# Three input tiles loaded into a spare buffer and copied into their slots by GpSimd

## The chip, the cores and the metric
One core of one Trainium2 chip. The metric is the device time of one execution in microseconds (us), the median of several runs.

## The reference
The input x is 2048 x 64 x 128 in float32. For every batch the Gram matrix of its 64 rows is formed, and the part above the diagonal (2016 numbers) is written out.

```python
gram = jnp.einsum('bfd,bgd->bfg', x, x)
return gram[:, _IU, _JU]      # _IU, _JU = np.triu_indices(64, k=1)
```

## The kernel before
The batches are worked in 64 units of 32, and four units make one of 16 groups. SyncE loads a unit (1 MB) into one of four slots of `x_sb`; unit k goes to slot k % 4, so its load waits until unit k - 4 has been transposed. TensorE transposes the unit, ScalarE moves it from PSUM to `xt_sb`, TensorE forms the products of it two units later, and VectorE moves them to `gram_sb` and, once for a group, transposes them into `square`. GpSimd then packs the rows of the triangles into `rows`, which has eight slots. ScalarE issues the stores of the first nine groups between its moves; SyncE issues the others when all loads have been issued. TensorE's program is a loop whose body is four units.

Of the kernel before, what the change touches and what calls it, by code (L numbers as in the profile page):

```python
def build(nc, x, out):
# [6 lines left out]
    P = 128  # L8
    BLK = 32
    B, F, D = x.shape  # L10
# [8 lines left out]
    FPP = 16  # L19
    UB = P * FPP // F  # L20
    M = UB // Q
    GU = BLK // M
# [5 lines left out]
    STEPS = 2  # L28
# [10 lines left out]
    XS, XTS, GS, QS = 4, 2, 4, 2  # L39
# [6 lines left out]
    TURNS = GROUPS // BG  # L46


    PBODY = XS
    AHEAD = 2  # L50
    PTURNS = UNITS // PBODY
    N = 512
    assert AHEAD == XTS and GU % XS == GU % XTS == PBODY % XS == PBODY % XTS == PARTS * PBODY % GS == GP % GS == 0
    assert UNITS == PTURNS * PBODY and GROUPS == TURNS * BG

# [23 lines left out]
    def place(half, i):  # L79
        return sum(F - 1 - r for r in range(half * HF + i))  # L80

    x_units = x.rearrange("(s q u m) (g t) d -> s u (m g) q (t d)", q=Q, u=GU, m=M, t=FPP)
    out_groups = out.rearrange("(s p) n -> s p n", p=P)

    with ExitStack() as ctx:
        def sb(name, shape):
            return ctx.enter_context(nc.sbuf_tensor(name, shape, fp32))

        def sem(name):
            return ctx.enter_context(nc.semaphore(name))  # L90

        x_sb = sb("x_sb", [P, XS, FPP * D])
        xt_sb = sb("xt_sb", [P, XTS, UB * F])
        gram_sb = sb("gram_sb", [P, 2, J, BLK])
        square = sb("square", [P, QS, SQ])
# [7 lines left out]
        zeroed = sem("zeroed")  # L103
        padded = sem("padded")
        loaded = [sem(f"loaded{s}") for s in range(XS)]
        begun = sem("begun")
        transposed = sem("transposed")

# [25 lines left out]
        def store(eng, done, n, begin, end):  # L134
            eng.dma_start(out_groups[n, :, begin:end], rows[:, n % RS, begin:end]).then_inc(done, 16)

        def rows_free(eng, n):

            if n >= RS:
                eng.wait_ge(stored[n % RS], n // RS * 16)  # L140

        def pack(eng, copy, done, before, n, pieces):

            for m, (half, i, count) in enumerate(pieces):
                same = [l for l in range(m) if pieces[l][0] == half]
                if same:

                    eng.wait_ge(done, before + same[-1] + 1)
                width = F - 1 - half * HF - i
                start = n % QS * SQ + (half * F + i + 1) * HF + i  # L150
                src = bass.AP(square[:, :, :].tensor, start, [[QS * SQ, P], [HF + 1, count], [HF, width]])
                at = place(half, i)
                dst = rows[:, n % RS, at:at + count * width].rearrange("p (r j) -> p r j", r=count)
                copy(dst, src).then_inc(done, 1)  # L154

        @block.gpsimd
        def _(pool):
            nc.gpsimd.memset(ident[:, :], 0.0).then_inc(ident_zeroed, 1)  # L158
            pool.wait_ge(ident_zeroed, 1)
            nc.gpsimd.affine_select(out=ident[:, :], in_=ident[:, :], compare_op=ALU.not_equal, fill=1.0,  # L160
                                    base=0, pattern=[[-1, P]], channel_multiplier=1).then_inc(ident_ready, 1)

            pool.wait_ge(padded, 1)
            for n in range(GROUPS - 1):
                pool.wait_ge(swapped, n + 1)
                rows_free(pool, n)
                pack(pool, nc.gpsimd.tensor_copy, packed, n * NP, n, MIXED)

            n = GROUPS - 1
            pool.wait_ge(swapped_low, 1)  # L170
            rows_free(pool, n)
            pack(pool, nc.gpsimd.tensor_copy, packed_last, 0, n, LOW_A)
            pool.wait_ge(swapped, GROUPS)
            pack(pool, nc.gpsimd.tensor_copy, packed_last, len(LOW_A), n, UP_C)

        @block.sync
        def _(sp):
            for n in range(GROUPS):
                for k in range(GU):
                    if n * GU + k >= XS:  # L180
                        sp.wait_ge(transposed, 2 * STEPS * (n * GU + k - XS + 1))
                    sp.dma_start(x_sb[:, k % XS, :], x_units[n, k]).then_inc(loaded[k % XS], 16)
            for n in range(len(STORE_AT), GROUPS - 1):
                sp.wait_ge(packed, (n + 1) * NP)
                store(sp, stored[n % RS], n, 0, NOUT)


            n = GROUPS - 1
            sp.wait_ge(packed_last, len(LOW_A))
            sp.wait_ge(packed_low, len(LOW_B))  # L190
            store(sp, stored_last, n, N0, NOUT)
            sp.wait_ge(packed_first, len(UP_A))
            store(sp, stored_last, n, 0, place(0, UC1))
            sp.wait_ge(packed_last, len(LOW_A) + len(UP_C))
            store(sp, stored_last, n, place(0, UC2), N0)
            for s in range(RS):
                sp.wait_ge(stored[s], 16 * len(range(s, n, RS)))
            sp.wait_ge(stored_last, 64)

        @block.tensor  # L200
        def _(pe):
            def transpose_unit(turn, k):
                pe.wait_ge(loaded[k % XS], 16 * (turn * (PBODY // XS) + k // XS + 1))
                for n in range(STEPS):

                    pe.wait_ge(moved, 2 * (STEPS * (turn * PBODY + k + AHEAD - 1) + n) + 2)
                    pe.sem_inc(begun, 1)
                    for t in range(TB):
                        c = (n * TB + t) * D
                        for half in range(2):  # L210
                            p0 = half * HP
                            last = nc.tensor.transpose(xt_ps[:, n, half, t, :], x_sb[p0:p0 + HP, k % XS, c:c + D],  # L212
                                                       ident[p0:p0 + HP, p0:p0 + HP])
                            if t == TB - 1:
                                last.then_inc(transposed, 1)

            def gram_unit(turn, k):

                pe.wait_ge(moved, 2 * STEPS * (turn * PBODY + k + 1 + AHEAD))
                for part in range(PARTS):  # L220
# [112 lines left out]
```

## Time and profile before

| what | before |
|---|---|
| time, median of 3 runs (lowest to highest) | 224.99 us (224.33 to 225.85) |
| the profiled execution: its own time, its span | 224.9 us, 223.0 us |
| TensorE: matmuls, weight loads | 186.0 us, 177.1 us busy |
| VectorE, ScalarE, GpSimd | 127.4, 136.3, 121.4 us busy |
| DMA | 83.82 MB, mean 376 GB/s |
| DMA of instructions, two queues | 16 packets, 0.18 MB |

The span runs from the first to the last event of the execution that was profiled. TensorE and the DMA engines are both busy through most of it, so the share of busy time alone does not say which of them a stage waits for.

### The profile page before, as it was taken

What the parts mean: (1) busy time and instruction counts of PE and PEld (TensorE: products, weight loads), DVE (VectorE), ACT (ScalarE), POOL (GpSimd) and SP (SyncE); (2) the same over time, 40 slices, a digit from 0 to 9 for tenths busy, and PEclk for the clock granted to TensorE, in tenths of its full rate; (3) what the DMA queues carried; (4) which work ended last, traced back from release to release, by engine and by line L of the source; (5) the groups of instructions that cost most, each with busy time, mean ns of one, the idle gap of its engine ahead of it and who ended that gap; (6) DMA issues with size and microseconds to landing.
All of it is one profiled execution on the core that took longest, in us unless ns stands there. A gap on an engine that the chain in (4) does not pass through costs nothing. (4 is left out here: it accounts for less than half of the span.)

```text
span 223.0 us, 22801 instructions
## 1 busy us (share of the span) xinstructions
PE 186.0 (83%) x10496; PEld 177.1 (79%) x10496; DVE 127.4 (57%) x157; ACT 136.3 (61%) x271; POOL 121.4 (54%) x515
## 2 busy tenths in 40 slices
PE   4639999999999999999999799979696996959200
PEld 4528899998999999998999799979695995959200
DVE  6001366666567676666676567664749265483182
ACT  0533377777777777777777677757575674737051
POOL 1000008585857676858576856767491926729041
PEclk9985799999999999999999999999999999999755
DMA  6992699999999999999999999999999999999935
GB/s 228 420 413 79 215 378 373 385 389 386 426 425 413 407 428 422 422 419 423 408 386 407 426 388 389 406 423 424 424 391 401 403 377 418 362 367 422 420 148 192
DMA packets 11968, 83.82 MB, mean 376 GB/s; under 512 B 1328, under 2 KB 1712, under 8 KB 3760
## 3 DMA queue, kind: packets, MB, share of 16 engines
q1 hardware_dynamic: 10512, 74.13, 83.1%
q10 hardware_dynamic: 1440, 9.50, 10.7%
q8 instruction: 7, 0.11, 0.2%
q14 instruction: 9, 0.07, 0.1%
HBM read 67.11 MB, written 16.52 MB: 375 GB/s over the span
## 5 line engine op out<-in xcount | busy, mean ns | idle before, releaser
L154 POOL COPY rows<-square 128x78 f32<-128x78 f32 (+32 forms) x509 | 120.7, 302 | 96.6 <-DVE square L292 95.8
L255 ACT COPY xt_sb<-xt_ps 128x512 f32<-128x512 f32 x256 | 131.5, 600 | 68.0 <-PE xt_ps L212 68.0
L229 PE MATMUL gram_ps<-xt_sb 128*32 128x64 f32 (+1 forms) x8448 | 113.5, 212 | 11.9 <-issue 9.6
L229 PEld LDWEIGHTS gram_ps<-xt_sb 128*32 128x32 f32 x8448 | 105.6, 113 | 16.9 <-issue 12.3
L286 DVE COPY gram_sb<-gram_ps 128x384 f32<-128x384 f32 x128 | 68.5, 550 | 87.9 <-PE gram_ps L229 83.8
L212 PE MATMUL xt_ps<-ident,x_sb 64*128 64x64 f32 x2048 | 79.7, 228 | 14.4 <-DMA x_sb<-x 13.4
L212 PEld LDWEIGHTS xt_ps<-ident,x_sb 64*128 64x128 f32 x2048 | 71.5, 141 | 18.2 <-issue 15.4
L292 DVE STREAM_TRANSPOSE square<-gram_sb 128x3072 f32<-128x3072 f32 (+2 forms) x17 | 54.1, 3188 | 1.7
L154 ACT COPY rows<-square 128x32 f32<-128x32 f32 (+13 forms) x14 | 3.5, 258 | 8.8 <-issue 8.4
L277 DVE MEMSET xt_sb<- 128x1024 f32 x4 | 3.6, 912 | 1.5 <-PEq L326 1.0
L255 ACT ACT_TABLE_LOAD x1 | 1.3, 1283 | 5.1 <-PE gram_ps L229 5.1
L154 DVE COPY rows<-square 128x126 f32<-128x126 f32 (+6 forms) x7 | 2.2, 310 | 0.3
L160 POOL TENSOR_SCALAR_AFFINE_SELECT ident<-ident 128x128 f32<-128x128 f32 x1 | 0.3, 294 | 0.2 <-POOL ident L158 0.2
L158 POOL MEMSET ident<- 128x128 f32 x1 | 0.2, 205 | 0.3 <-POOLq L326 0.3
L326 POOL MEMSET const-float32-0.0<- 128x1 f32 x1 | 0.1, 99 | 0.2 <-issue 0.2
L279 DVE MEMSET square<- 128x64 f32 x1 | 0.1, 112 | 0.0
L326 POOL MEMSET const-bfloat16-1.0<- 128x1 bf16 x1 | 0.1, 102 | 0.0
L326 POOL MEMSET const-uint8-127<- 128x1 uint8 x1 | 0.1, 102 | 0.0
L326 POOL MEMSET const-float32-1.0<- 128x1 f32 x1 | 0.1, 99 | 0.0
## 6 DMA issues: line engine op xcount, KB each, us to landing
x_sb<-x SPq DMA_DIRECT2D x64, 1024.0 KB, 8.2
out<-rows ACTq DMA_DIRECT2D x9, 1008.0 KB, 9.8
out<-rows SPq DMA_DIRECT2D x6, 1008.0 KB, 17.9
out<-rows SPq DMA_DIRECT2D x1, 370.5 KB, 2.7
out<-rows SPq DMA_DIRECT2D x1, 248.0 KB, 3.1
out<-rows ACTq DMA_DIRECT2D x1, 207.0 KB, 2.6
out<-rows SPq DMA_DIRECT2D x1, 182.5 KB, 3.3
```

Of the source, the lines that this page charges most:

```text
L154: copy(dst, src).then_inc(done, 1)
L158: nc.gpsimd.memset(ident[:, :], 0.0).then_inc(ident_zeroed, 1)
L160: nc.gpsimd.affine_select(out=ident[:, :], in_=ident[:, :], compare_op=ALU.not_equal, fill=1.0, base=0, pattern=[[-1, P]], channel_multipl ...
L212: last = nc.tensor.transpose(xt_ps[:, n, half, t, :], x_sb[p0:p0 + HP, k % XS, c:c + D], ident[p0:p0 + HP, p0:p0 + HP])
L229: last = nc.tensor.matmul(products(n)[q * BLK:(q + 1) * BLK, j0:j0 + F - i0, m], xt_sb[:, k % XTS, c + i0:c + i0 + HF], xt_sb[:, k % XTS, ...
L255: nc.scalar.copy(dst[:, n, half, :, :, :], src).then_inc(moved, 1)
L277: nc.vector.memset(of_part(k, part), 0.0).then_inc(zeroed, 1)
L279: nc.vector.memset(square[:, :, J * HF:SQ], 0.0).then_inc(padded, 1)
L286: nc.vector.tensor_copy(gram_sb[:, g, :, k * MP:(k + 1) * MP], products(k)).then_inc(evicted, 1)
L292: nc.vector.transpose(square[:, g, j0 * HF:j1 * HF].rearrange("p (j i) -> p j i", j=j1 - j0), gram_sb[:, g, j0:j1, :]).then_inc(done, 1)
L326: nc = bacc.Bacc("TRN2", target_bir_lowering=False, num_devices=1)
```

## The change
A spare buffer with room for three units is added, and a semaphore for each of its rooms. SyncE issues the loads of units 6, 7 and 8 into it without a wait. GpSimd, ahead of its first packing, copies each of them into the slot of `x_sb` when the unit that was in that slot has been transposed, and signals the slot's own semaphore.

```diff
+    EARLY = range(6, 9)
...
+        spare = sb("spare", [P, len(EARLY), FPP * D])
...
+        loaded_early = [sem(f"loaded_early{s}") for s in range(len(EARLY))]
...
+            for n, k in enumerate(EARLY):
+                pool.wait_ge(loaded_early[n], 16)
+                pool.wait_ge(transposed, 2 * STEPS * (k - XS + 1))
+                nc.gpsimd.tensor_copy(x_sb[:, k % XS, :], spare[:, n, :]).then_inc(loaded[k % XS], 16)
+
             pool.wait_ge(padded, 1)
             for n in range(GROUPS - 1):
...
                 for k in range(GU):
+                    if n * GU + k in EARLY:
+                        e = EARLY.index(n * GU + k)
+                        sp.dma_start(spare[:, e, :], x_units[n, k]).then_inc(loaded_early[e], 16)
+                        continue
                     if n * GU + k >= XS:
                         sp.wait_ge(transposed, 2 * STEPS * (n * GU + k - XS + 1))
                     sp.dma_start(x_sb[:, k % XS, :], x_units[n, k]).then_inc(loaded[k % XS], 16)
```

## Rows read from the trace of the kernel before

**Rows 1.** Busy time by stretch: the engines with (instructions), TensorE's clock, DMA share, GB/s.
```profile
12.00:16.00 4.00, 0.23 (x19) 0.07 (x9) 0.00 (x0) 1.37 (x3) 0.00 (x0) 0.88 0.98 401
...
20.00:24.00 4.00, 3.53 (x130) 3.28 (x134) 0.56 (x1) 1.79 (x4) 0.00 (x0) 0.50 0.41 129
...
60.00:100.00 40.00, 40.00 (x2353) 38.39 (x2341) 27.08 (x32) 29.92 (x59) 27.69 (x120) 1.00 1.01 419
```

**Rows 2.** Timeline of TensorE: start, length, what, [idle before <- what ended it].
```profile
16.11 2.45 PE L229 MATMUL gram_ps<-xt_sb 128*32 128x64 f32 x107 [3.88 <-issue]
...
20.18 1.00 PE L212 MATMUL xt_ps<-ident,x_sb 64*128 64x64 f32 x13 [0.36 <-issue]
...
23.96 0.54 PE L229 MATMUL gram_ps<-xt_sb 128*32 128x64 f32 x15 [0.29 <-issue]
...
30.21 1.21 PE L212 MATMUL xt_ps<-ident,x_sb 64*128 64x64 f32 x32
...
102.93 1.21 PE L212 MATMUL xt_ps<-ident,x_sb 64*128 64x64 f32 x32 [0.43 <-DMA x_sb<-x]
```

## The prediction

> Where the change acts, from 18 to 32 us, the kernel is bound by TensorE and not by its loads. The DMA engines have a lull there, share 0.41 from 20 to 24 us, while TensorE is at half clock [rows 1]. The change puts three loads of 1 MB into this lull; at the 419 GB/s of the saturated stretch each is about 2.5 us of transfer [rows 1].
>
> That takes away no wait of TensorE: after its start it waits for a load again only at 102.93 us [rows 2]. Nor do the loads get ahead for long. Load 9 still needs the slot of unit 5, transposed from 30.21 us [rows 2], so the DMA engines now go idle from about 26 to 31 us instead. By 31.4 us the kernel before had moved 8.9 MB, about 8.5 loads, against 9 then: a gain of half a load, about 1.3 us. GpSimd's copies lie before its first packing, at 34.5 us, and are off the path.
>
> What it adds: on its first pass through the loop TensorE stops where nothing but issue is shown. I read this as its program being fetched by the same DMA engines. With those full (share 0.98) the stop was 3.88 us; in the lull two were 0.36 and 0.29 us [rows 1, 2]. The three loads now fall on these two. If each grows to between 1.5 and 3.9 us, TensorE loses 2.3 to 7.2 us, and all later loads wait for its transposes; as the second stop is partly past the traffic, I take 4.3 us. The sum is 225.0 + 4.3 - 1.3 = 228.0 us.
>
> The strongest way to the other side: the fetches are not delayed and the roughly 6 us of idle DMA are mostly filled in a kernel that is DMA-bound later, which gives 220 us.
>
> I predict 228.0 us, range 223.0 to 231.5; chances: faster by over 1% 0.17, within 1% 0.31, slower by over 1% 0.52.

## The result, and the profile after

The changed kernel is slower by about 2%. Ratios in this document leave out executions in a slower state of the chip, which the medians include, so a ratio can differ by some tenths of a per cent from the quotient of two medians.

| | before | after |
|---|---|---|
| time, median (lowest to highest) | 225.41 us (224.33 to 225.85) | 230.13 us (229.72 to 231.01) |
| ratio, 95% interval | | 1.0204, 1.0154 to 1.0254 |
| span of the profiled execution | 223.0 us | 227.8 us |
| data moved, mean rate | 83.82 MB, 376 GB/s | 83.82 MB, 368 GB/s |

The same stretches of the changed kernel as in [rows 1], and two behind them (columns as there):

```profile
12.00:16.00 4.00, 0.83 (x35) 0.61 (x32) 0.00 (x0) 2.00 (x4) 0.00 (x0) 1.00 1.03 414
20.00:24.00 4.00, 1.39 (x37) 1.27 (x41) 0.00 (x0) 0.63 (x2) 0.21 (x1) 0.50 1.02 422
24.00:28.00 4.00, 2.34 (x117) 2.20 (x110) 0.56 (x1) 0.63 (x2) 1.68 (x1) 0.50 0.37 152
28.00:32.00 4.00, 4.00 (x175) 3.82 (x166) 1.05 (x2) 2.06 (x4) 1.60 (x1) 0.62 0.00 0
32.00:36.00 4.00, 3.99 (x209) 3.73 (x198) 2.17 (x5) 2.47 (x5) 2.20 (x2) 1.00 0.00 0
60.00:100.00 40.00, 39.13 (x2270) 37.44 (x2259) 26.40 (x34) 28.76 (x56) 27.75 (x116) 1.00 1.01 405
```

The lull from 20 to 24 us is full now (share 1.02 against 0.41), and the DMA engines stand still from 28 to 36 us instead (0.00). TensorE does less in the stretch that was filled: 1.39 us of matmuls against 3.53 us.

TensorE's timeline of the changed kernel, where it answers to [rows 2]. The last row is its first wait for a load after the start-up:

```profile
16.38 1.66 PE L243 MATMUL gram_ps<-xt_sb 128*32 128x64 f32 x107 [3.54 <-issue]
...
22.61 1.00 PE L226 MATMUL xt_ps<-ident,x_sb 64*128 64x64 f32 x13 [3.32 <-issue]
...
27.76 0.55 PE L243 MATMUL gram_ps<-xt_sb 128*32 128x64 f32 x15 [1.66 <-issue]
...
34.84 1.22 PE L226 MATMUL xt_ps<-ident,x_sb 64*128 64x64 f32 x32
...
85.90 1.22 PE L226 MATMUL xt_ps<-ident,x_sb 64*128 64x64 f32 x32 [0.86 <-DMA x_sb<-x]
```

TensorE comes back from its second stop at 16.38 us, before at 16.11. The third and the fourth stop, which were 0.36 and 0.29 us, are 3.32 and 1.66 us. The transposes of unit 5, from 30.21 us before, begin at 34.84 us: 4.63 us later, of a span that grew by 4.8 us.

What the stops wait for can be read from the trace's list of single DMA transfers. It holds five instruction transfers of 16,384 bytes in the first 50 us, on one queue, then none until 208.59 us (before) and 214.03 us (after) while the loop is run over and over, and TensorE comes back from each of its four stops shortly after one of them (us from the start of the span; the fifth ends no stop):

```
            before                            after
   transfer        TensorE resumes    transfer        TensorE resumes
    7.39 - 8.34     9.62               7.81 - 8.73    10.12
   13.62 - 14.62   16.11              14.04 - 15.05   16.38
   17.79 - 18.75   20.18              20.37 - 21.33   22.61
   21.49 - 22.52   23.96              25.41 - 26.41   27.76
```

In all eight cases TensorE resumes 1.28 to 1.49 us after the transfer has ended. So I read the stop as a wait for the next 16 KB of TensorE's program. The transfer itself takes about 1 us in both kernels; what has changed is when it starts: 2.58 us later for the third and 3.92 us later for the fourth. The Trainium skill, page "Runtime: NRT & Kernel Launch", section "Instruction fetch mechanics", says that an engine's program is refilled in blocks of 16 KiB through a DMA queue of its own; the sizes and the queue here agree.

The change's view of the DMA queue shows how the early loads come to be in front of that fetch. Issues by SyncE, changed kernel:

```profile
8.21 4.81 SPq L196 DMA_DIRECT2D x_sb<-x  x2
13.06 2.37 SPq L192 DMA_DIRECT2D spare<-x  x3
36.12 8.80 SPq L196 DMA_DIRECT2D x_sb<-x  x4
```

Loads 6 to 8 are issued at 13 to 15 us, behind loads 2 to 5. The next one, load 9, is issued at 36.12 us, when unit 5 has been transposed.

TensorE's clock lengthens the loss. Units 3 and 4 in both timelines, first of the kernel before:

```profile
24.43 1.55 PE L212 MATMUL xt_ps<-ident,x_sb 64*128 64x64 f32 x32
25.91 1.64 PE L229 MATMUL gram_ps<-xt_sb 128*32 128x64 f32 x128
27.52 1.22 PE L212 MATMUL xt_ps<-ident,x_sb 64*128 64x64 f32 x32
```

and of the changed kernel:

```profile
28.24 1.97 PE L226 MATMUL xt_ps<-ident,x_sb 64*128 64x64 f32 x32
30.14 1.99 PE L243 MATMUL gram_ps<-xt_sb 128*32 128x64 f32 x128
32.14 1.22 PE L226 MATMUL xt_ps<-ident,x_sb 64*128 64x64 f32 x32
```

Unit 3 begins 3.81 us late, which is the lateness of the fetches (27.76 - 23.96 = 3.80). Its transposes and the products behind them take 0.42 and 0.35 us more: the granted clock was 0.50 (1.2 GHz) until about 31 us, before only until about 25 us. From unit 4 on the distance is 4.62 us, and the pace is the same again. The stretches in which the clock rises, first of the kernel before, then two of the changed kernel:

```profile
25.00:26.00 1.00, 1.00 (x35) 0.93 (x34) 0.11 (x1) 0.49 (x2) 0.00 (x0) 0.87 0.41 172
```

```profile
30.00:31.00 1.00, 1.00 (x46) 0.88 (x47) 0.00 (x0) 1.00 (x3) 0.60 (x1) 0.50 0.00 0
31.00:32.00 1.00, 1.00 (x97) 1.00 (x88) 0.49 (x1) 0.44 (x1) 1.00 (x1) 0.99 0.00 0
```

GpSimd's copies, from the page of the changed kernel:

```profile
L171 POOL COPY x_sb<-spare 128x2048 f32<-128x2048 f32 x3 | 5.7, 1898 | 28.3 <-PE xt_ps L226 28.3
```

The three copies take 1.90 us each and wait for TensorE, not the other way round. The last ends at 35.4 us, and GpSimd then waits 3.65 us for the first group to pack.

### The profile page after: what moved, and what is told of

The parts are those of the page before. It is cut to its first block and busy times, and to the rows that moved or that the text cites. A ratio compares the mean times of both kernels' runs of the same rounds, so it can differ in the third digit from the quotient of the medians.

```text
span 227.8 us, 22807 instructions
## 1 busy us (share of the span) xinstructions
PE 190.3 (84%) x10496; PEld 181.0 (79%) x10496; DVE 127.3 (56%) x157; ACT 136.3 (60%) x271; POOL 127.2 (56%) x518
## 2 busy tenths in 40 slices
DMA packets 11968, 83.82 MB, mean 368 GB/s; under 512 B 1328, under 2 KB 1712, under 8 KB 3760
## 5 line engine op out<-in xcount | busy, mean ns | idle before, releaser
L243 PE MATMUL gram_ps<-xt_sb 128*32 128x64 f32 (+1 forms) x8448 | 115.8, 214 | 12.3 <-issue 10.0
L243 PEld LDWEIGHTS gram_ps<-xt_sb 128*32 128x32 f32 x8448 | 107.8, 115 | 17.6 <-issue 12.8
L226 PE MATMUL xt_ps<-ident,x_sb 64*128 64x64 f32 x2048 | 81.7, 231 | 15.2 <-DMA x_sb<-x 11.5
L226 PEld LDWEIGHTS xt_ps<-ident,x_sb 64*128 64x128 f32 x2048 | 73.2, 144 | 19.1 <-issue 16.3
L171 POOL COPY x_sb<-spare 128x2048 f32<-128x2048 f32 x3 | 5.7, 1898 | 28.3 <-PE xt_ps L226 28.3
```

The costliest lines, as they stand in the source:

```text
L171: nc.gpsimd.tensor_copy(x_sb[:, k % XS, :], spare[:, n, :]).then_inc(loaded[k % XS], 16)
L243: last = nc.tensor.matmul(products(n)[q * BLK:(q + 1) * BLK, j0:j0 + F - i0, m], xt_sb[:, k % XTS, c + i0:c + i0 + HF], xt_sb[:, k % XTS, ...
```

## The experiments

The theory was that TensorE's program arrives late because the early loads keep the DMA engines busy. Rivals: GpSimd's copies and later packing cost the time; and, on the side of gain, filling the idle time of the DMA engines is worth several microseconds. All four kernels were timed beside the kernel before on the same chip (225.22 us median). The edits are shown against the changed kernel, that of the early loads alone against the kernel before.

### The old waits put back

```diff
                         e = EARLY.index(n * GU + k)
+                        sp.wait_ge(transposed, 2 * STEPS * (n * GU + k - XS + 1))
                         sp.dma_start(spare[:, e, :], x_units[n, k]).then_inc(loaded_early[e], 16)
```

> The changed kernel with the old waits put back: loads 6, 7 and 8 still go to the spare room and GpSimd still copies them, but each is issued only when unit 2, 3, 4 has been transposed, as before. Theory (TensorE's program is fetched late behind the early loads): TensorE's third and fourth stop on issue are short again, 0.3 to 0.5 us each instead of 3.32 and 1.66 us, and the time goes back to 224 to 226.5 us. Rival (the copies by GpSimd, 1.90 us each, and the later packing cost the time): it stays at 229 to 231 us.

Measured: 225.6 us, ratio 0.9968 (0.9917 to 1.0019). Its timeline of TensorE, from the longest of its ten executions (226.26 us):

```profile
20.03 0.65 PE L227 MATMUL xt_ps<-ident,x_sb 64*128 64x64 f32 x13 [0.64 <-issue]
20.60 1.48 PE L244 MATMUL gram_ps<-xt_sb 128*32 128x64 f32 x113
24.03 0.38 PE L244 MATMUL gram_ps<-xt_sb 128*32 128x64 f32 x15 [1.95 <-issue]
...
29.79 1.22 PE L227 MATMUL xt_ps<-ident,x_sb 64*128 64x64 f32 x32
```

The copies and the spare room are there, and the loss is gone: the rival falls. The expected size of the stops was missed, 0.64 and 1.95 us instead of 0.3 to 0.5. In this execution TensorE was at full clock from 20 to 24 us, did the 113 products in 1.48 us and so came sooner to the end of its program block; the moments at which it resumed, 20.03 and 24.03 us, are those of the kernel before (20.18 and 23.96). The moment of resuming is the better measure, and the length of a stop is not.

### The early loads alone

The spare room, its semaphores and a wait for them at the end are added too; those lines are left out here.

```diff
...
+                    if n * GU + k == EARLY[0]:
+                        for e, u in enumerate(EARLY):
+                            sp.dma_start(spare[:, e, :], x_units[u // GU, u % GU]).then_inc(loaded_early[e], 16)
                     if n * GU + k >= XS:
                         sp.wait_ge(transposed, 2 * STEPS * (n * GU + k - XS + 1))
                     sp.dma_start(x_sb[:, k % XS, :], x_units[n, k]).then_inc(loaded[k % XS], 16)
...
```

> The kernel before, which loads units 6, 7 and 8 into their slots with its old waits, and beside it three loads of the same units into the spare room at the early moment, which nobody reads and no copy follows; so 3.1 MB more are moved. Theory: the third and fourth stop on issue grow to about 3.3 and 1.7 us as in the changed kernel, and the time is 228.5 to 231 us without any copy. Rival (the copies): 224.5 to 226 us.

Measured: 229.87 us, ratio 1.018 (1.0094 to 1.0266).

```profile
21.95 1.01 PE L222 MATMUL xt_ps<-ident,x_sb 64*128 64x64 f32 x13 [2.56 <-issue]
...
27.36 0.54 PE L239 MATMUL gram_ps<-xt_sb 128*32 128x64 f32 x15 [1.92 <-issue]
...
34.84 1.22 PE L222 MATMUL xt_ps<-ident,x_sb 64*128 64x64 f32 x32
```

Loads that nobody uses, and no copy, give the loss of the whole change: unit 5 starts at 34.84 us. That this is to the hundredth as in the changed kernel is chance: TensorE came back 0.66 and 0.40 us earlier here (21.95 and 27.36 us), and the products behind unit 3 took 2.40 us instead of 1.99. The third stop, 2.56 us, missed the expected 3.3 us. The extra 3.1 MB cost nothing beside that: by 40 us this kernel had moved 13.57 MB and the changed kernel 10.41 MB, so they were moved in time in which the DMA engines of the changed kernel stood still.

### One early load instead of three

```diff
-    EARLY = range(6, 9)
+    EARLY = range(6, 7)
```

> The changed kernel with one early load, unit 6, instead of three. Its transfer ends at about 20.6 us. Theory: the third stop grows to between 2 and 3.3 us, as its fetch still meets traffic, and the fourth is short again (0.3 to 0.5 us), since no load is under way then; time 226.5 to 228.5 us. Rival (each copy costs a third of the loss, through GpSimd): also about 226.5 to 227 us, but with both stops as long as in the changed kernel or both short, and TensorE losing time elsewhere.

Measured: 228.06 us, ratio 1.0131 (1.0091 to 1.0171).

```profile
22.17 1.01 PE L226 MATMUL xt_ps<-ident,x_sb 64*128 64x64 f32 x13 [2.28 <-issue]
23.11 2.95 PE L243 MATMUL gram_ps<-xt_sb 128*32 128x64 f32 x128
25.98 1.22 PE L226 MATMUL xt_ps<-ident,x_sb 64*128 64x64 f32 x32
...
31.43 1.22 PE L226 MATMUL xt_ps<-ident,x_sb 64*128 64x64 f32 x32
```

The third stop is long (2.28 us), and the fourth, expected at 0.3 to 0.5 us, has vanished: behind 23.11 us there are 128 products without a gap. Its fetch ran from 23.49 to 24.45 us, when no load was under way. So each stop follows the traffic that is there at its own fetch; the third fetch met the one early load and began at 19.73 us, 1.94 us later than before. Unit 5 starts 1.22 us later than before; the profiled execution took 226.66 us, 1.8 us more than that of before, and the median of the ten timed ones is 2.8 us more. The rest of that is not explained by this timeline.

### The early loads behind the last fetch

```diff
                         e = EARLY.index(n * GU + k)
+                        if e == 0:
+                            sp.wait_ge(transposed, 2 * STEPS * 3 + 1)
                         sp.dma_start(spare[:, e, :], x_units[n, k]).then_inc(loaded_early[e], 16)
```

> The changed kernel with its three early loads issued together a little later, when half of unit 3 has been transposed (about 25 us), so behind the last stop of TensorE on issue. Load 6 is then later than before the change, loads 7 and 8 are 1.5 to 4 us earlier. Theory: both stops are short, and as TensorE waits for no load in this stretch, time is that of the kernel before or up to 1.3 us less, 223.5 to 226 us. If filling the idle time of the DMA engines is worth what it was meant to be worth, it is 220 to 223 us; if the copies cost the time, 229 to 231 us.

Measured: 224.46 us, ratio 0.9971 (0.993 to 1.0011). Stretches of it (columns as above), then its timeline of TensorE:

```profile
20.00:24.00 4.00, 3.21 (x152) 2.94 (x153) 0.79 (x2) 1.72 (x4) 0.00 (x0) 0.82 0.01 4
24.00:28.00 4.00, 3.99 (x227) 3.77 (x227) 1.44 (x3) 2.94 (x6) 0.00 (x0) 1.00 0.56 207
28.00:32.00 4.00, 4.00 (x272) 3.85 (x262) 3.27 (x3) 3.23 (x7) 1.90 (x1) 1.00 0.99 408
```

```profile
18.43 2.42 PE L228 MATMUL xt_ps<-ident,x_sb 64*128 64x64 f32 x32
...
23.33 0.38 PE L245 MATMUL gram_ps<-xt_sb 128*32 128x64 f32 x15 [0.79 <-issue]
...
29.12 1.22 PE L228 MATMUL xt_ps<-ident,x_sb 64*128 64x64 f32 x32
```

With the lull left empty (share 0.01 from 20 to 24 us) the third and fourth fetch begin at 17.64 and 21.16 us, as early as before the change (17.79 and 21.49), and the loss is gone, although the spare room, the copies and the three loads in a row are all there. The time is that of the kernel before within the interval, and the 220 to 223 us of the hoped-for gain are not reached.

The kernels side by side, start of unit 5's transposes in the profiled execution against the time:

| kernel | unit 5, us (shift) | ratio of the times |
|---|---|---|
| before | 30.21 | 1 |
| old waits put back | 29.79 (-0.42) | 0.9968 |
| early loads behind the last fetch | 29.12 (-1.09) | 0.9971 |
| one early load | 31.43 (+1.22) | 1.0131 |
| early loads alone | 34.84 (+4.63) | 1.018 |
| the change | 34.84 (+4.63) | 1.0204 |

The shift is of one execution each. Those with the old waits (226.26 us) and with the loads behind the last fetch (222.89 us) were the longest and the shortest of their ten, so the shifts of -0.42 and -1.09 us are not a measure of a gain.

## Why the prediction came close, and where it missed

The forecast was slower, at 228.0 us in a range of 223.0 to 231.5; 230.13 us was measured. The direction and the mechanism held. Of the terms of the sum, TensorE's loss was taken too small, and the gain from the head start did not come.

**Main cause.** The early loads delay the fetch of TensorE's program. On its first pass through its loop TensorE runs out of program four times, and each time resumes 1.28 to 1.49 us after a 16 KB instruction transfer. With three loads of 1 MB put into the lull of the DMA engines, the third and fourth of these transfers start 2.58 and 3.92 us later, TensorE comes out of the fourth stop 3.80 us later, and unit 5 is transposed 4.63 us later. All loads behind it wait for such transposes, and the DMA engines, busy from then on, do not make it up: by 60 us the changed kernel had moved 18.00 MB against 20.02 MB, by 150 us 55.13 against 57.11, and 2.0 MB are 4.8 us at the 419 GB/s that the kernel before moved from 60 to 100 us. The span grows by 4.8 us. The early loads alone, read by nobody, took 229.87 us (ratio 1.018), with unit 5 as late; the changed kernel with the old waits for these loads, spare room and copies kept, took 225.6 us (0.9968); with the three loads issued together when half of unit 3 had been transposed, behind the last of these fetches, 224.46 us (0.9971).

**"TensorE, not its loads, bounds this stretch."** Right. Before the change TensorE waited for no load between its start-up and 102.93 us, so earlier loads had no wait to remove in this stretch.

**"The two short stops grow by 4.3 us together."** The stops grew by that, from 0.36 and 0.29 us to 3.32 and 1.66 us, 4.33 us in all. But the term for TensorE's loss was too small: unit 5 was 4.63 us late. The lateness of the fetches made 3.80 us of it; the clock made most of the rest, as it stayed at 0.50 until about 31 us instead of 25 us and unit 3 took 0.77 us more. The prediction had no term for the clock. The stops' sum exceeds 3.80 us because TensorE had come to the third stop about half a microsecond earlier than before. That the stops grew by just the forecast figure is partly luck: it was chosen from 2.3 to 7.2 us.

**"The loads get half a load ahead, a gain of 1.3 us."** This is the step that failed. The head start was there: when unit 5 had been transposed, the changed kernel had moved 9.50 MB (by 36.06 us) and the kernel before 8.91 MB (by 31.4 us). But no data moved from 27.2 to 37.5 us, where an idle time from about 26 to 31 us had been forecast, and TensorE's own progress had to start the loads again: load 9 was issued at 36.12 us, when unit 5 had been transposed, and its first bytes moved 1.3 us later. By 40 us the changed kernel had moved 10.41 MB, just what the kernel before had moved 4.63 us earlier (10.40 MB by 35.37 us), so the head start was spent: 4.63 us at unit 5, 4.8 us in the span. Without this term the sum was 225.0 + 4.3 = 229.3 us, within a microsecond of the result.

**"The copies by GpSimd are off the path."** Right. They took 1.90 us each, ended at 35.4 us, and GpSimd then waited 3.65 us for its first packing. With the old waits put back and the copies kept, the kernel took 225.6 us (ratio 0.9968), so they cost nothing measurable.

**The other side, 220 us by filling idle DMA time,** did not come. The lull was filled, and ten idle microseconds took its place behind it. With the three loads issued behind the last fetch the lull was emptier than before (0.01 busy from 20 to 24 us), and the kernel took 224.46 us, so the idle time there costs nothing that can be seen.

Why the fetch starts late was inferred and not isolated. Fetches take the same 1 us once they have begun, so the time goes by ahead of it. In the kernel before, the third and fourth fetch began 1.68 and 1.31 us after TensorE's return from the stop ahead of them; among the early loads it was 3.99 and 2.80 us. So the two fetches were held up by 2.31 and 1.49 us of their own, together the 3.80 us by which TensorE came late out of the fourth stop. With one early load it was 3.55 us for the third fetch, which met the load, and 1.32 us for the fourth, which did not. The Trainium skill, page "DMA: Bandwidth & Descriptors", section "Queues, rings and completion order", says that a DMA engine alternates between its queues but finishes a whole packet of typically about 9 to 17 descriptors of one before it turns to the next. Pieces of 8 KB took about 0.31 us in this trace, so an estimate from that page, with one piece for a descriptor, is a hold-up of at most 2.8 to 5.3 us, less where the packet is already under way. The 2.31 and 1.49 us lie below that, which fits and does not show it: no run here varied the packets.

## What to carry to other kernels

A lull of the DMA engines early in a kernel may be what lets an engine's program arrive in time. Before filling it, look at the stops that end on "issue" during the first pass through a long loop body, and at the instruction transfers in the list of DMA transfers. If transfers are to be moved earlier, place them behind the last of these fetches, and first ask whether any engine waits for them: here none did, so there was nothing to win, and a load that is ahead stays ahead only as far as the slots behind it allow.

## What the runs showed of the hardware

- A single 1 MB load in the way of a fetch is enough: with one early load instead of three, the third fetch began 3.55 us after TensorE's last return, with three 3.99 us, without early loads 1.68 us. For this one fetch it mattered little whether one load or three were queued; the three reached the fourth fetch as well.
- The length of a stop depends on the clock at which TensorE ran up to it. With the old waits put back, the profiled execution had the clock at full speed (1.00) from 20 to 24 us where it was 0.50 before the change; the stop grew from 0.29 to 1.95 us, while the moment of resuming moved by 0.07 us only.
- A stop of the same kind is in both kernels once more at the end. Before the last 51 products TensorE stops for 4.02 us before the change and 4.21 us after it, on issue, under stores that keep the DMA engines at 1.01; an instruction transfer runs ahead of each return (208.59 to 209.52 us before the change, return at 210.97 us; 214.03 to 214.97 us after it, return at 216.51 us).
